# The softmax maximum subtracted inside TensorE's transposition of the scores

## The edit

VectorE no longer forms `line - reach`. TensorE makes the transposed difference as two matmuls that accumulate in bank 5: `line` against the identity, then `reach` against a negated identity, which VectorE makes once. The second waits for the complete maximum. `line` and `reach` are now read by TensorE, so their next writers wait for `s_ex_ps` in place of `s_below` and `s_max1`.

```diff
-        below, at = carve(r_tmp, at, (P,), fp32)
+        negative, at = carve(r_tmp, at, (P,), fp32)
...
             def load_flags(it, c):
 
-                hold(sp, (s_below, step_of(it, c) - ROUND + 1))
+                hold(sp, (s_max, step_of(it, c) - ROUND + 1))
...
             def place_line(it, c):
 
-                hold(act, (s_line_ps, step_of(it, c) + 1), (s_below, step_of(it, c)))
+                hold(act, (s_line_ps, step_of(it, c) + 1), (s_ex_ps, step_of(it, c)))
...
             def transpose_exponents(it, c):
 
                 need(pe, s_carry, step_of(it, c) + 1)
-                need(pe, s_below, step_of(it, c) + 1)
-                tr(bank(5, P), below, ident[:, :]).then_inc(s_ex_ps, 1)
+                mm(bank(5, P), line, ident[:, :], start=True, stop=False)
+                need(pe, s_max, step_of(it, c) + 1)
+                mm(bank(5, P), reach, negative, start=False, stop=True).then_inc(s_ex_ps, 1)
...
             gather_queries(0, 0)
+            pe.wait_ge(s_negative, 1)
...
                 scan(ahead, flag_line(c, 0), line, -BIG).then_inc(s_ahead, 1)
                 need(dve, s_ahead, step_of(it, c) + 1)
-                need(dve, s_max1, step_of(it, c))
+                need(dve, s_ex_ps, step_of(it, c))
...
-            def subtract_maximum(it, c):
+            def complete_maximum(it, c):
...
                 v.scalar_tensor_tensor(reach, flag_line(c, 3), carry[:, 1:2], reach, ALU.add, ALU.max)\
                     .then_inc(s_max, 1)
-                need(dve, s_max, step_of(it, c) + 1)
-                need(dve, s_ex_ps, step_of(it, c))
-                v.tensor_tensor(below, line, reach, ALU.subtract).then_inc(s_below, 1)
...
+            v.tensor_scalar(negative, ident[:, :], -1.0, None, ALU.mult).then_inc(s_negative, 1)
```

More of the change, by code:

```diff
@@ L296, in graph_layer @@
         s_max = sem("maximum_complete")
-        s_below = sem("maximum_subtracted")
+        s_negative = sem("negative_identity_made")
         s_ex_ps = sem("exponents_transposed")
@@ L1369, in group @@
                 if g == 0 and chain:
-                    subtract_maximum(it, first)
+                    complete_maximum(it, first)
                 if g == 3:
```

## The computation

```python
ep = ef @ We + be
scores = jnp.einsum('ehd,ehd->eh', q[dst], k[src] + ep[:, None, :]) * scale
scores = scores * ew[:, None]
m = jax.ops.segment_max(scores, dst, num_segments=n)
m = jnp.where(jnp.isfinite(m), m, 0.0)
ex = jnp.exp(scores - m[dst])
s = jax.ops.segment_sum(ex, dst, num_segments=n)
attn = ex / s[dst]
out = jax.ops.segment_sum(attn[:, :, None] * v[src], dst, num_segments=n)
```

## Baseline

| | |
|---|---|
| time, median of 3 runs | 2071.12 us (2070.76 to 2072.95) |
| the profiled execution: its own time | 2078.91 us |
| the profiled execution: span of the trace | 2077.1 us |
| TensorE matmul, busy in the span | 1741.7 us, 84% |
| TensorE weight load, busy | 1299.4 us, 63% |
| VectorE, busy | 1697.9 us, 82% |
| ScalarE, busy | 1221.2 us, 59% |
| GpSimd, busy | 1060.5 us, 51% |
| mean granted TensorE clock | 0.935 |

### One profiled run, no edit

One profiled execution on the slowest core, in us unless ns is written; L12 is line 12 of the kernel. 1 busy time (PEld: TensorE's weight loads), 2 busy tenths in 40 slices (PEclk: granted clock), 3 DMA queues, 4 the chain that ended last, 5 costly groups with the idle time before them and its releaser, 6 DMA issues. The chain is left out here.

```text
span 2077.1 us, 43849 instructions
## 1 busy us (share of the span) xinstructions
PE 1741.7 (84%) x9468; PEld 1299.4 (63%) x9469; DVE 1697.9 (82%) x3223; ACT 1221.2 (59%) x4681; POOL 1060.5 (51%) x1138
## 2 busy tenths in 40 slices
PE   4888578887878888788888888888887699999998
PEld 2444356665656655566666666666665488888886
DVE  3674599999999989999999999999998466666664
ACT  2555067777767767676776767767777333333332
POOL 5444566666656656566665656656662122222221
PEclk9999689999999999999998989989999899999999
DMA  6113787777768777677776877777784000100000
GB/s 192 73 76 88 199 239 216 228 227 208 236 205 226 222 206 227 206 227 213 216 226 206 236 206 232 229 205 227 220 224 148 21 30 30 30 30 30 30 30 26
DMA packets 210473, 340.12 MB, mean 164 GB/s; under 512 B 32960, under 2 KB 146880, under 8 KB 210320
## 3 DMA queue, kind: packets, MB, share of 16 engines
q0 software_dynamic: 70960, 235.73, 38.5%
q1 hardware_dynamic: 139360, 102.97, 17.4%
HBM read 317.56 MB, written 21.02 MB: 163 GB/s over the span
## 5 line engine op out<-in xcount | busy, mean ns | idle before, releaser
L637 POOL DMA_INDIRECT sb_r_ring<-kv_table,sb_index x880 | 856.5, 973 | 496.5 <-issue 250.8
L683 ACT ACTIVATE sb_r_ring<-sb_r_ring,sb_r_tmp 128x33 f32<-128x33 f32 x3520 | 787.5, 310 | 0.3
L933 PE MATMUL ps<-sb_r_ring,sb_r_tmp 128*128 128x264 f32 x1760 | 527.7, 426 | 28.4 <-ACT sb_r_ring L683 17.5
L897 PE MATMUL ps<-sb_r_q,sb_r_tmp 128*128 x2640 | 370.8, 295 | 35.3 <-issue 16.8
L683 ACT ACTIVATE sb_r_tmp<-ps 1x256 f32<-1x256 f32 (+1 forms) x385 | 175.3, 455 | 363.8 <-PE ps L909 216.2
L933 PEld LDWEIGHTS ps<-sb_r_ring,sb_r_tmp 128*128 128x128 f32 x1760 | 321.3, 203 | 76.5 <-issue 27.2
L897 PEld LDWEIGHTS ps<-sb_r_q,sb_r_tmp 128*128 128x128 bf16 x2640 | 268.1, 105 | 130.4 <-issue 73.0
L1254 DVE TENSOR_TENSOR sb_r_ring<-sb_r_ring,ps 128x1024 f32<-128x1024 f32 x220 | 266.3, 1210 | 25.8 <-issue 13.0
L824 ACT ACTIVATE sb_r_ring<-ps,sb_cols 128x256 f32<-128x256 f32 x200 | 94.8, 474 | 306.8 <-PE ps L1042 306.8
L1244 DVE TENSOR_TENSOR sb_r_ring<-sb_r_ring,ps 128x1024 f32<-128x1024 f32 x220 | 266.2, 1210 | 7.5 <-DMA sb_r_ring<-kv_table,sb_index 6.3
L1262 DVE TENSOR_REDUCE sb_r_tmp<-sb_r_ring 128x32 f32<-128x1024 f32 x220 | 265.1, 1205 | 0.0
(11 more groups left out here) (141 smaller groups left out, 1838.3 us busy)
## 6 DMA issues: line engine op xcount, KB each, us to landing
sb_r_tmp<-rel_table SPq DMA_DIRECT2D x220, 128.0 KB
sb_r_tmp<-in_ef SPq DMA_DIRECT2D x440, 64.0 KB
sb_r_ring<-kv_table,sb_index POOLq DMA_INDIRECT x880
kv_table<-sb_r_ring SPq DMA_DIRECT2D x50, 260.0 KB, 2.1
sb_r_tmp<-flag_table SPq DMA_DIRECT2D x55, 128.0 KB
sb_r_ring<-in_x SPq DMA_DIRECT2D x5, 1280.0 KB, 12.6
sb_r_ring<-in_x SPq DMA_DIRECT2D x25, 256.0 KB, 2.7
out<-sb_r_ring SPq DMA_DIRECT2D x25, 256.0 KB, 2.1
```

Of the source, the lines that this page charges most:

```text
L637: pool.indirect_dma_start(out=ring[:, c % RING, a, :], out_offset=None, in_=kv_table, in_offset=bass.IndirectOffsetOnAxis(ap=index[:, c // ...
L683: return nc.scalar.activation(out, in_, ACT.Copy, **kw)
L897: last = mm(queries_ps(c)[:, a, :], hotT[:, c % RING, a, :], part_of(blocks[c % 2 * GROUP_ITEMS + a // HALVES], part), start=(part == 0), ...
L933: last = mm(bank(6 + i, ROW), hot32[:, c % 2, a, :], ring[:, c % RING, a, D:KV], start=(half == 0), stop=(half == HALVES - 1))
```

## On the chip

New time over old: 1.0072, so slower.

The changed kernel takes 2089.47 us (2084.0 to 2091.59), against 2072.68 us for the kernel before on the same chip: a ratio of 1.0072, with a 95% interval of 1.0052 to 1.0093. It is slower by about 15 us, where 14 us of gain were forecast.

A forecast was written before the change was run, and what follows sets the result against it. VectorE was taken to bound the edge stage, busy 1182 of 1240 us. Removing the subtraction frees 17.6 us; with a fifth lost in VectorE's waits, about 14 us remain, giving 2057 us, between 2050 and 2068.

The forecast's parts named there:

- The saving itself: VectorE, edge stage: without the subtraction the one-hot comparison starts 0.32 us earlier per step, 17.6 us in all, about 14 remaining.
- the groups that follow can take up half a microsecond before VectorE needs their results: TensorE, edge stage: 0.5 us more per step, 27 us in all, mostly absorbed; a fifth of the gain lost.
- where I had 0.8: TensorE, edge stage: two f32 matmuls (four passes) at 128 columns take about 0.8 us, replacing one 0.30 us pass.
- The rival that I named: TensorE limits the step's first two groups: its 27 us come in whole, about 2098 us; chance of slower 0.08.

## Afterwards

### Why the prediction was wrong

The main cause of the outcome: VectorE's saving was real and worth 12.6 us, but two costs stood against it: 14.1 us for TensorE's four passes and 15.7 us for the new place of VectorE's code, each measured with the other absent (12 and 13 us with it present). The measured change is +15 us (ratio 1.0072, 1.0052 to 1.0093).

- **The saving itself was sized rightly.** I expected 0.32 us in each of 55 steps, and 14 us left in the end. In the trace the one-hot comparison starts 0.27 us after the second maximum in place of 0.60, 17.3 us over 53 steps. With one TensorE pass as before and VectorE's code moved by eight instructions the kernel took 2059.28 us, a ratio of 0.9939 (0.9918 to 0.9961): 12.6 us faster.

- **The step that failed first: "the groups that follow can take up half a microsecond before VectorE needs their results".** I read TensorE's 208 us of idle time in the stage as room, and put half a microsecond on every step. The passes take 0.61 us at the higher level of TensorE's granted clock and 1.07 at the lower, where I had 0.8, and the mean delay is smaller than half a microsecond: with four passes the gathering of queries starts 1.83 us after the second maximum, with one pass 1.51 (54 steps). But it is uneven. At the higher level the queries start after 1.12 us with four passes and 1.22 with one, so nothing is lost; at the lower, in some 22 steps, they start after 2.74 and 1.94 us. The four passes cost 14.1 us, measured by putting one pass in place of four with all else equal (ratios 1.0007 and 0.9939), and 17 us when VectorE's subtraction is left in place (1.0083). As far as the traces show it, the delay goes by way of the exponentials and the copy of the one-hots to ScalarE, which from there to the placing of the fade (the factor by which VectorE scales the running sums) works without a gap, and VectorE waits for the fade. Before the change, in a step that began at the lower clock, VectorE came to the fade 0.27 us after it was ready. The change took 0.32 us out of VectorE's way and put time into the other, so the saving turned into a wait by its own size. The wait for the fade came to 22.5 us in the edge window with four passes and to 8.7 us with one, and in a step at the lower clock to 0.80 and 0.34 us. That this wait is the whole of the passes' cost is not shown: an exchange of two VectorE operations took the wait away but put the addition right behind the fading on which it depends, 15 us more there; and in the kernel with the subtraction left in place, 17 us slower than before, the trace has 11.3 us of this wait against 10.2 before. What else the passes cost stays open.

- **The term that was missing: where VectorE's code lies.** Nothing in the forecast had the stall at the loop's jump back, though the page before has it, as 25.8 us of idle time ahead of the multiplication by the queries (eight waits of some 3.2 us). Ten recorded instructions of VectorE fewer in a pass of the loop (five subtractions and five waits), and six fewer ahead of it, put the loop's end at another place. The stall grew from 3.23 to 3.93 us, and a gap of 0.48 us came ahead of the scaling at the end of each pass. Eight tiny VectorE operations ahead of the loop, with not one instruction of the loop changed, brought the stall to 3.15 us, took the gap away, and took 13 us off the time (2073.98 us, ratio 1.0007); with one TensorE pass the same eight operations took off 15.7 us. With VectorE's subtraction put back, and so its code as long as before, the stall was 3.13 us. The transfers of instructions fit this: in the changed kernel the first around a jump starts 0.5 to 1.3 us ahead of the stall and the next 0.5 to 1.2 us into it, with the code moved they start 2.5 to 3.7 and 0.4 to 1.2 us ahead. The Trainium skill states in "Runtime: NRT & Kernel Launch", section "Instruction fetch mechanics", that a taken branch to code outside the window that is held forces a fetch of the target before execution goes on. The stall of VectorE at every jump agrees with that, 2.7 to 4.8 us in the traces here. The same section of the Trainium skill gives blocks of 16 KiB. The transfers inside the loop are of 8 KB here, and the measurement decides. Other engines pay otherwise at the same jump: in the changed kernel's trace ScalarE takes 3.0 to 3.7 us from its branch to its next instruction, most of it behind work that is queued already, and TensorE 0.3 us, so its longer code costs nothing there.
  That a boundary of the code lies just ahead of the scaling, near the loop's end, is inferred from the place of the gap and of the transfers, of which the trace does not say for which engine they are. The stalls and gaps make 9 us (eight times 0.78 + 0.36); for the rest of the 13 to 16 us the traces show a longer wait for the fade (35.2 us against 28.3 from the comparison to the fading over 53 steps, with one TensorE pass, without and with the eight operations) and a lower granted clock in that stage (0.92 against 0.95), not what links them.

- **The rival that I named was half right.** I gave 2098 us for TensorE as the limit, with its 27 us coming in whole and VectorE's saving only becoming waiting. TensorE's passes did turn the saving into waiting, but at half that price, by the traces mainly in the steps at the lower clock and by way of ScalarE, and the other half of the loss came from the place of VectorE's code.

### What to carry to other kernels

Idle time summed over a stage is no room for delay: before work is put on an engine, follow what it delays, engine by engine, to the next place where the bounding engine waits or nearly waits, and compare the delay with the time to spare there, less what the bounding engine itself gains. For TensorE do this at both levels of its granted clock: here the passes were free at the higher one and delayed the queries by 0.8 us at the lower. A loop can cost an engine time at every jump back, 3 to 4 us on VectorE here, and a change in the number of instructions can move that price by as much as the operation taken out was worth. So look for waits at the period of the loop before and after, and try a few idle instructions ahead of the loop before a change is judged.

### What the runs showed of the hardware that was not expected

- The jump back of a loop stalls VectorE for about 3.2 us in the kernel before, eight times in the trace, and the profile puts four of these stalls (six after the change) down to TensorE. TensorE's own jump back takes 0.3 us.
- Eight operations of 1 x 8 elements ahead of a loop made the kernel 13 to 16 us faster, with the loop itself unchanged.
- A VectorE operation right behind one that it depends on starts later: from the fading to the multiplication, which does not depend on it, it took 18.4 us over 53 steps, from the fading to the addition, which does, 33.3 us, 0.28 us more each.
- Four f32 passes on TensorE started the work behind them no later than one pass at the higher granted clock (1.12 and 1.22 us after the second maximum), and 0.8 us later at the lower (2.74 and 1.94).
